# Three, four and one query and key products per step of a mixer body, in place of two, four and two

**Profile.** The page is one execution under the profiler, slowest core; times in us unless marked ns, Lnnn a source line. Parts: engine busy times, 40 slices in busy tenths (PEclk is TensorE's granted clock), DMA queues, the critical chain, the costliest instruction groups (busy, mean ns, idle before and its releaser), DMA issues.

```text
span 1297.9 us, 25743 instructions
## 1 busy us (share of the span) xinstructions
PE 1128.6 (87%) x7606; PEld 689.1 (53%) x7607; DVE 961.6 (74%) x2388; ACT 553.8 (43%) x1211; POOL 496.7 (38%) x490
## 2 busy tenths in 40 slices
PE   6659999899899989989989989996369989998984
PEld 2225655656566556556655665655135555555552
DVE  6373895986986896797698698887767756666767
ACT  2516446436635625636634734542412223333321
POOL 0524233223332342343333322221279924444346
PEclk9869999899989989989989989996579989999997
DMA  9101010110101002002001001132533212222235
GB/s 368 44 0 42 1 33 18 35 51 18 34 30 40 30 6 67 18 17 68 18 17 50 24 29 50 36 98 66 170 97 121 85 33 43 43 44 50 38 93 178
DMA packets 62496, 74.79 MB, mean 58 GB/s; under 512 B 11189, under 2 KB 54845, under 8 KB 61637
## 3 DMA queue, kind: packets, MB, share of 16 engines
q1 hardware_dynamic: 55220, 63.64, 15.0%
q0 software_dynamic: 6144, 8.92, 4.0%
q10 hardware_dynamic: 1040, 1.05, 0.3%
HBM read 47.37 MB, written 26.49 MB: 57 GB/s over the span
## 4 chain that ended last, share of the span: by engine, by line
PE 41%; DVE 25%; issue 20%; POOL 6%; ACT 3%; DVEq 2%; DMA 2%; SPq 1%; POOLq 0%; ACTq 0%
PE bank L516 15%; PE bank L1025 7%; PE bank L897 4%; PE bank L1035 3%; PE bank L1059 3%; DVE arena L1556 2%; PE bank L880 2%; POOL arena L1460 1%; PE bank L858 1%; PE bank L889 1%; DVE arena L1541 1%; DVE arena L1537 1%; PE bank L753 1%; DVE arena L1652 1%; POOL consts L1452 1%
## 5 line engine op out<-in xcount | busy, mean ns | idle before, releaser
L516 PE MATMUL bank<-arena 128*128 128x512 f16 (+3 forms) x2592 | 532.3, 360 | 27.7 <-DVE arena L1853 18.2
L516 PEld LDWEIGHTS bank<-arena 128*128 128x128 f16 (+1 forms) x2592 | 247.8, 101 | 280.7 <-DVE arena L1853 19.0
L1025 PE MATMUL bank<-arena 128*128 x720 | 174.8, 386 | 20.1 <-issue 16.4
L1414 POOL TENSOR_TENSOR arena<-arena 128x512 f32<-128x512 f32 x31 | 40.0, 1292 | 272.1 <-DVE arena L1657 270.5
L1951 DVE SCALAR_TENSOR_TENSOR arena<-bank,gate_w,arena 128x256 f32 x240 | 104.7, 477 | 28.0 <-issue 25.4
L1025 PEld LDWEIGHTS bank<-arena 128*128 x720 | 68.6, 99 | 90.5 <-issue 28.2
L1035 PE MATMUL bank<-arena 128*128 x720 | 88.8, 273 | 1.2 <-issue 0.7
L1035 PEld LDWEIGHTS bank<-arena 128*128 128x128 f16 x720 | 70.1, 98 | 23.9 <-issue 4.0
L897 PE MATMUL bank<-arena 128*128 128x65 f32 x512 | 78.6, 317 | 0.0
L897 PEld LDWEIGHTS bank<-arena 128*128 128x128 f32 x512 | 73.8, 229 | 2.6
L1347 ACT ACTIVATE arena<-bank 128x512 f32<-128x512 f32 x60 | 35.8, 597 | 90.3 <-PE bank L1025 90.3
(11 more groups left out here) (269 smaller groups left out, 2136.0 us busy)
## 6 DMA issues: line engine op xcount, KB each, us to landing
arena<-in_ew SPq DMA_DIRECT2D x32, 384.0 KB, 2.9
arena<-in_x SPq DMA_DIRECT2D x10, 512.0 KB, 4.6
res_dram<-arena SPq DMA_DIRECT2D x9, 512.0 KB, 3.2
arena<-res_dram SPq DMA_DIRECT2D x32, 128.0 KB, 2.0
tok_dram<-arena SPq DMA_DIRECT2D x32, 128.0 KB, 1.9
tok_rows<-arena SPq DMA_DIRECT2D x32, 128.0 KB, 1.8
x_res<-arena SPq DMA_DIRECT2D x32, 128.0 KB, 1.8
arena<-x_res SPq DMA_DIRECT2D x8, 512.0 KB, 4.7
```

What stands on the lines that cost most here:

```text
L516: mm = eng.matmul(o, xa if w_moving else wa, wa if w_moving else xa, start=start and n == 1, stop=stop and n == last)
L1025: mm = pe.matmul(o, row_of(w[wi][:, :, at:at + EI]), tok_groups[:, bass.ds(g, 1), xi, k, :, :].rearrange("p g b n -> p (g b) n"), start=(n ...
L1414: nc.gpsimd.tensor_tensor(o, o, mh_g, ALU.mult).then_inc(out_chain, 1)
```

**Old kernel.**

| | before |
|---|---|
| time, median of 3 runs | 1301.38 us (1296.99 to 1305.43) |
| the profiled execution's own time | 1299.74 us |
| its span in the profile | 1297.9 us |
| mean granted TensorE clock | 0.924 |
| TensorE (PE) busy | 1128.6 us, 87% |
| VectorE (DVE) busy | 961.6 us, 74% |
| ScalarE (ACT) busy | 553.8 us, 43% |
| GpSimd (POOL) busy | 496.7 us, 38% |

**Task.**

```python
h = _layernorm(x) * (1 + ca) + sa
xn = layernorm(h);  x_t = xn @ W_up_l.T + b;  r_t = xn @ W_up_r.T + b
x_c = silu(causal_conv(x_t))
q = x_c @ W_q.T + b_q;   k = (x_c @ W_k.T + b_k) / 8;   v = x_t @ W_v.T + b_v
i_pre, f_pre = soft_cap(x_c @ W_i.T + b_i), soft_cap(x_c @ W_f.T + b_f)
# scan over tokens: c = fe * c + ie * v k^T;  n = fe * n + ie * k;  out = c q / max(n q, 1)
out = (layernorm_per_head(o * scan) + x_c @ W_skip.T + b_skip) * silu(r_t)
x = x + ga * (out @ W_down.T + b_down + h)
x = x + gb * moe(layernorm(x) * (1 + cb) + sb)
```

**Change tried.** q2 goes from the third step (the first of its four products) to the end of the second, and k2 from the fourth step (the first of its two) to the end of the third. The total is the same, and so is the order of the eight projections.

```diff
-FILL = ([], ["q0", "q1"], ["q2", "q3", "k0", "k1"], ["k2", "k3", "gates", "dec"])
+FILL = ([], ["q0", "q1", "q2"], ["q3", "k0", "k1", "k2"], ["k3", "gates", "dec"])
```

**After the run.** New time over old: 0.9956, so close to no change.

| | before | after |
|---|---|---|
| time, median of 9 runs each | 1298.73 us (1295.35 to 1305.43) | 1292.80 us (1290.11 to 1298.49) |
| ratio to before, 95% interval | | 0.9956 (0.9935 to 0.9978) |
| the profiled execution's own time, its span | 1299.74 us, 1297.9 us | 1295.12 us, 1293.3 us |
| mean granted TensorE clock | 0.924 | 0.934 |
| TensorE busy | 1128.6 us | 1112.3 us |

The gain is small but clear of the spread: 0.2 to 0.65%.

The account below looks back on a forecast made before the run. VectorE was taken to set the pace in the second and third steps. Per group 4.7 - 2.65 - 0.66 = 1.4 us more, 8 to 10 us over six to seven bodies: 1310 us, range 1279 to 1319.

Parts of the forecast that it names:

- the filled wait: Third step's inter-chunk products (L880): TensorE's wait falls from 3.43 to 0.78 us, without low clock; step ends 4.7 us sooner.
- where the wait comes back: Fourth step's score products: TensorE waits about 4 us there for ScalarE's copy of the skip product, behind VectorE's row maximum.
- lose 4.7 us in the fourth step: Behind the new wait at the scores, the low clock costs TensorE 4.7 us per group; no low clock: three in ten.
- VectorE's chain: VectorE in the third step gains only the 0.66 us per group for which it waited for the slow TensorE.
- the fourth step's projection: One projection, 12 products, fewer in the fourth step: 2.65 us less per group.

**Why the prediction was wrong.**

Forecast were 1310 us, slightly slower; measured were 1292.80 against 1298.73 us, a ratio of 0.9956 (0.9935 to 0.9978). The course of events was as forecast, the price of one event was not, and one wait was missed.

**The main cause.** VectorE, not TensorE, sets the pace from the second step to the end of the third. The fourth step's score products may start when ScalarE has copied the skip product out of its bank; it does so behind the softmax of the routing, which needs VectorE's row maximum of the routing logits. The change let TensorE finish the third step 4.3 to 4.8 us sooner, and it waited for that chain: 4.0 to 5.2 us per body, where it had waited up to 2.0. With the routing, the row maximum at its head, moved ahead of four layer-norm operations in VectorE's order, and nothing else changed, the new split took 1261.83 us, 3.0% under the kernel before; the same move with the old split gave 0.7%. What the change did gain is mainly the 2.65 us projection that left the fourth step, where TensorE is on the path: with that half alone (two, five, one) the kernel took 1295.04 us, a ratio of 0.9967, and with only the other half (three, three, two) 1299.73 us, a ratio of 0.9998.

**Right: the filled wait brings little by itself.** The forecast had the wait in the third step fall from 3.43 to 0.78 us, with no low clock behind it. It fell to 0.84 us, with a granted clock of 1.00 through the step.

**Right: where the wait comes back.** The forecast was a wait of about 4 us at the fourth step's scores, with the low clock behind it. It is 4.01 us in the body that the forecast was read from and up to 5.20 in others, and the granted clock over the 6.5 us behind it is 0.57.

**Wrong: the price of that low clock.** The step that failed is "lose 4.7 us in the fourth step". The 4.7 us were what the low clock had cost in the third step, behind a wait of 3.43 us; there it lasted 10.2 us, all of it with TensorE at work. In the fourth step it lasted 6.8 us in each of the six bodies, and it began while TensorE was still waiting: 1.3 to 1.6 us of it had gone by when the scores started behind a wait of 4.01 us, and 2.4 to 3.0 us behind one of 5.2. So 3.8 to 5.5 us of work met the low clock, and it cost 1.8 to 2.7 us per body, about half of that. And two of the six loop bodies paid 1.6 to 1.7 us of it before the change too, since every second body is longer; the forecast was read from one body of the short kind. The net over six bodies is +10.4 us, not 28. Keeping TensorE busy in that wait with 16 unneeded products fits the size: the stretch from the scores to the next state products fell from 53.4 to 42.9 us over six bodies. That kernel took 1281.01 us, but of the 10.8 us that its profiled execution was shorter 9.2 lay in the expert stage, for a cause that is not shown.

**Missed: the gate columns.** With one projection less ahead of them, the next group's first products wait 1.02 us for ScalarE's read of the gate columns, where they waited 0.30 us: 0.7 us per body, +3.6 us in all. It is the same chain one step on: ScalarE reads the gate columns behind the fourth step's softmax, which waited 1.19 us for VectorE's row maximum and began at 601.08 us, when TensorE was already at the transposes of the gate columns (600.92).

**The sum again, measured.** VectorE's chain gave 5.8 us (forecast: 0.66 us per body, 4 us), the fourth step's projection 15.6 us (forecast: 2.65 us per body, 16 us), the low clock took 10.4 us (forecast: 28 us) and the gate columns 3.6 us: -7.4 us over the loop. The first, second and fourth terms alone would have given -18 us; so the sign hung on one term, and that term had been carried over from another step.

What stays open is when the clock falls and for how long: in the third step of the body that the forecast was read from it fell 0.4 us after TensorE had gone on and stayed low for 10.2 us, in the fourth it fell within the wait and stayed low for 6.8 us. No run here varied the wait alone.

**What to carry to other kernels.**

When work is moved to fill an engine's wait, follow that engine to its next wait and ask which engine ends it: if the chain that ends it runs through another engine's program order, move the head of that chain forward first, and the filling is then worth four to five times as much (2.3% of the time and not 0.44%; 28.1 us of the profiled loop and not 7.4). A low clock costs what of it falls on work that is on the path: 10.2 us of it in the third step, which VectorE paces, held up the next scores by 0.7 to 1.1 us, and 6.8 us of it in the fourth, begun within a wait, cost 1.8 to 2.7 us. So its price in one step is no measure for another. And read more than one body of a loop before a sum is made: here every second one was different.

**What the hardware showed that was not expected.**

The low clock behind the fourth step's wait lasted the same 6.8 us behind every wait, and the longer wait left less of it for the work: about 5.5 us of work behind a wait of 4.01 us, 3.8 us behind 5.20. These lines of TensorE of the changed kernel, from another body, show the last: the first six products at 512 columns are partly slow (2.36 us), the next six take the 1.46 us of full clock. Below them stand the stretches of this body, in the wait, behind it and after (columns as above).

```profile
275.68 2.08 PE L858 MATMUL bank<-arena 64*128 64x128 f32 x16 [5.20 <-ACT arena L1264]
277.69 2.36 PE L516 MATMUL bank<-arena 128*128 128x512 f16 x6
279.88 0.38 PE L833 MATMUL bank<-arena,ones 128*128 128x512 f16 x1
280.10 1.46 PE L516 MATMUL bank<-arena 128*128 128x512 f16 x6
```

```profile
272.75:275.65 2.90, 0.00 (x0) 0.00 (x0) 2.41 (x5) 0.88 (x4) 1.65 (x2) 0.50 0.00 0
275.68:279.50 3.82, 3.82 (x21) 2.50 (x22) 2.40 (x13) 3.82 (x11) 0.72 (x1) 0.50 0.00 0
279.55:284.00 4.45, 4.45 (x27) 2.52 (x24) 2.15 (x4) 3.24 (x6) 0.00 (x0) 1.00 0.67 222
```

Nor did the length of the wait alone say whether the clock fell: it did behind 1.97 us in the kernel before and did not behind 1.74 us in the kernel with added products. With q2 alone moved it fell in one body 2.5 us after a wait of 0.84 us, and in the other five it did not.

The four layer-norm operations of VectorE took 3.27 us ahead of the routing and 1.79 us behind it. In the first place GpSimd was at work on products of two inputs all the while, in the second it was idle for the larger part. GpSimd of the changed kernel, then of the one with the routing first:

```profile
577.07 1.36 POOL L1414 TENSOR_TENSOR arena<-arena 128x512 f32<-128x512 f32 x1 [1.74 <-DVE arena L1657]
578.60 1.43 POOL L1417 TENSOR_TENSOR arena<-arena 128x512 f32<-128x512 f32 x1 [0.16 <-POOL arena L1414]
```

```profile
563.90 1.27 POOL L1419 TENSOR_TENSOR arena<-arena 128x512 f32<-128x512 f32 x1
566.18 0.83 POOL L1425 TENSOR_TENSOR arena<-arena 128x256 f32<-128x256 f32 x1 [1.01 <-DVE arena L1723]
```

Of the four operations in the changed kernel the first and the third took 0.41 and 0.40 us. The second and the fourth, which began while a product of GpSimd ran, took 1.35 us each and ended 0.15 us behind that product. In the longer bodies three of the four are caught so, 4.43 us in all, and this is what makes those bodies longer. The Trainium skill (SBUF — State Buffer, "SBUF: two separate sides") describes a pair of ports that VectorE and GpSimd share as an exclusive lock; these times fit that, but no run here took GpSimd's work away. So a part of that placing's gain, 1.5 us of VectorE per body and 2.6 in the longer ones, may be this and not the order alone.
